# Token numbers scattered and rows gathered in the first expert layer, with the recurrence's heavy transfers placed one per chunk

### What is the reference?

```python
h = _layernorm(x, axis=-1) * (1 + ca) + sa
x = x + ga * _L0_attn_ref(h, ...)            # RWKV-6: S = diag(exp(-exp(w_t))) S + k_t^T v_t
h = _layernorm(x, axis=-1) * (1 + cb) + sb
x = x + gb * _L0_ffn_ref(h, ...)
...                                          # layer 1: linear attention, experts with top 2 of 4

def _L0_ffn_ref(h, router_w, w1, b1, w2, b2):    # 2 x 1024 tokens, D 128, F 256, 16 experts
    logits = x @ router_w
    assign = jnp.argmax(logits, axis=-1)
    w = jax.nn.sigmoid(jnp.take_along_axis(logits, assign[:, None], axis=1)[:, 0])
    hh = jnp.einsum('nd,edf->nef', x, w1) + b1
    hh = jax.nn.gelu(hh, approximate=False)
    all_out = jnp.einsum('nef,efd->ned', hh, w2) + b2
    out = jnp.take_along_axis(all_out, assign[:, None, None], axis=1)[:, 0, :]
    return (out * w[:, None]).reshape(b, s, d)
```

### Which lines change?

The DRAM table holds a token number (4 bytes) in each slot instead of a row of h. Each chunk's h is kept in DRAM by a plain store (keep_h), the token numbers are scattered to the slots, and the expert phase loads the token numbers of a tile and gathers the tile's rows of h on GpSimd, into a ring of eight buffers. The results go to a compact table of 31 x 128 rows. The zero fill of the row table is gone; the token table is zeroed by one store. The other heavy transfers of the SP queue each wait for the state of a chunk. Routing batches are of 3, 2, 2 and 1 chunks instead of 4, 2, 1 and 1, and their steps move to chunks 4 to 7; in the tail the heads are normalised before the last-but-one batch is routed. The sixteen products that count the tokens of each expert become one reduction on VectorE and one product. Some dummy products of TensorE (keep_busy) are fewer.

```diff
-SLOTS = E0 * REGION + (2 * EXTRA0 + 1) * P
-BATCHES = ((0, 4), (4, 6), (6, 7), (7, 8))
-SLABS = ((0,), (1, 2), (3, 4), (5, 6, 7))
+SLOTS = (E0 + EXTRA0) * P
+TABLE0 = E0 * REGION + (EXTRA0 + 1) * P
+BATCHES = ((0, 3), (3, 5), (5, 7), (7, 8))
...
-            sp.wait_ge(s_set, 3)
+            sp.wait_ge(s_set, 5)
             staged = t["moe1_w"].rearrange("e p n -> p e n")
             w1, w3 = t["moe_w1"].rearrange("e p n -> p e n"), t["moe_w3"].rearrange("e p n -> p e n")
+            slots = t["moe1_slots"].rearrange("(q k p) n -> k p q n", k=2, p=P)
+            h_rows = t["moe0_h"].rearrange("(b c p) n -> p b c n", b=BATCH, p=P)
+
+            def keep_h(n):
+                sp.wait_ge(s_nmod, n * 4 + 4)
+                sp.dma_start(h_rows[:, :, n, :], h_bc[:, :, n, :]).then_inc(s_hout, 16)
+
+            def stage_second(e):
+                sp.dma_start(t["moe1_w"][e, :, 2 * F1:2 * F1 + MAIN1].rearrange("p (f n) -> p f n", f=FULL1),
+                             t["moe_w2"][e, 0:MAIN1, :].rearrange("(f p) n -> p f n", p=P)).then_inc(s_w2, 16)
+
+            sp.dma_start(t["moe0_tokens"].rearrange("(p k) o -> p (k o)", p=P), zeros[:, :]).then_inc(s_table, 16)
+            sp.wait_ge(s_state, 3 * 1)
             sp.dma_start(staged[:, :, 0:F1], w3).then_inc(s_w2, 16)
+            sp.wait_ge(s_state, 3 * 2)
             sp.dma_start(staged[:, :, F1:F1 + TAIL1], w1[:, :, MAIN1:F1]).then_inc(s_w2, 16)
             sp.dma_start(staged[:, :, F1 + TAIL1:2 * F1], w1[:, :, 0:MAIN1]).then_inc(s_w2, 16)
+            keep_h(0)
+            sp.wait_ge(s_state, 3 * 3)
             for e in range(E1_LIVE):
-                sp.dma_start(t["moe1_w"][e, :, 2 * F1:2 * F1 + MAIN1].rearrange("p (f n) -> p f n", f=FULL1),
-                             t["moe_w2"][e, 0:MAIN1, :].rearrange("(f p) n -> p f n", p=P)).then_inc(s_w2, 16)
+                stage_second(e)
+            keep_h(1)
+            sp.wait_ge(s_state, 3 * 4)
             sp.dma_start(staged[0:TAIL1, :, 2 * F1 + MAIN1:],
                          t["moe_w2"][:, MAIN1:F1, :].rearrange("e p n -> p e n")).then_inc(s_w2, 16)
             sp.dma_start(staged[TAIL1:P, :, 2 * F1 + MAIN1:],
                          blank[TAIL1:P, 0:1, 0:C].to_broadcast([P - TAIL1, E1_LIVE, C])).then_inc(s_w2, 16)
-            regions = t["moe0_slots"][0:E0 * REGION, :].rearrange("(e s k p) n -> s k p e n", e=E0, k=2, p=P)
-            for g, slabs in enumerate(SLABS):
-                for s in slabs:
-                    for k in range(2):
-                        sp.dma_start(regions[s, k], blank[:, 0:1, 0:C].to_broadcast([P, E0, C])).then_inc(s_slab[g], 16)
-                if g == 1:
-                    sp.dma_start(wall[:, :, :], t["experts0"].rearrange("e p n -> p e n")).then_inc(s_wall, 16)
-            sp.dma_start(t["moe0_slots"][E0 * REGION:, :].rearrange("(q p) n -> p q n", p=P),
-                         blank[:, 0:1, 0:C].to_broadcast([P, 2 * EXTRA0 + 1, C])).then_inc(s_slab[len(SLABS) - 1], 16)
-            slots = t["moe1_slots"].rearrange("(q k p) n -> k p q n", k=2, p=P)
+            sp.dma_start(wall[:, 0:E0 // 2, :], t["experts0"][0:E0 // 2].rearrange("e p n -> p e n")).then_inc(s_wall, 16)
+            keep_h(2)
+            sp.wait_ge(s_state, 3 * 5)
+            sp.dma_start(wall[:, E0 // 2:, :], t["experts0"][E0 // 2:].rearrange("e p n -> p e n")).then_inc(s_wall, 16)
+            keep_h(3)
             for k in range(2):
+                sp.wait_ge(s_state, 3 * (6 + k))
                 sp.dma_start(slots[k], blank[:, k:k + 1, :].to_broadcast([P, SLOTS1 // T1, PAY])).then_inc(s_fill, 16)
+                keep_h(4 + k)
+            keep_h(6)
+            keep_h(7)
...
+                if i == 4:
+                    chosen(0, range(0, 6))
                     one_hot(0)
+                if i == 6:
+                    chosen(1, range(6, 10))
+                    one_hot(1)
...
-            steps(dve, front, step, (statistics, last_but_one, normalise, place_last_but_one, output, moe_input,
+            steps(dve, front, step, (statistics, normalise, last_but_one, output, place_last_but_one, moe_input,
                                      route_last))
...
-                    pool.indirect_dma_start(out=t["moe0_slots"], out_offset=bass.IndirectOffsetOnAxis(
-                        ap=slot[:, c:c + 1], axis=0), in_=h_all[:, c, :], in_offset=None).then_inc(s_sent, 16)
+                    pool.indirect_dma_start(out=t["moe0_tokens"], out_offset=bass.IndirectOffsetOnAxis(
+                        ap=slot[:, c:c + 1], axis=0), in_=tok[:, c:c + 1], in_offset=None).then_inc(s_sent, 16)
...
+                if i == 5:
                     slots_of(0)
                     send(range(0, 2))
-                if i == CHUNKS - 1:
-                    send(range(2, 6))
+                if i == 6:
+                    send(range(2, 4))
+                if i == 7:
+                    send(range(4, 6))
+                    slots_of(1)
+                    send(range(6, 8))
...
+            def load_tokens(d):
                 r = sp.value_load(row[0:1, d:d + 1], min_val=0, max_val=E0 * REGION + EXTRA0 * P)
-                sp.wait_ge(e_xt, d + 1)
-                sp.dma_start(xg[:, d, :], t["moe0_slots"][bass.ds(r, P), :]).then_inc(s_xd[d], 16)
-
-            def store(g):
-                sp.wait_ge(e_y, (g + 1) * HALF)
-                sp.dma_start(firsts[:, g * HALF:(g + 1) * HALF, :], yg[:, g * HALF:(g + 1) * HALF, :])\
-                    .then_inc(s_out[g], 16)
-
-            def store_extra(a, b):
-                sp.wait_ge(e_y, E0 + b)
-                sp.dma_start(t["moe0_slots"][AT + a * P:AT + b * P, :].rearrange("(k p) n -> p k n", p=P),
-                             yg[:, a:b, :]).then_inc(s_outd, 16)
+                sp.dma_start(xi[:, E0 + d:E0 + d + 1], t["moe0_tokens"][bass.ds(r, P), :]).then_inc(s_xi[2 + d], 16)
 
             sp.wait_ge(s_sent, 16 * TILES)
-            for g, (a, b) in enumerate(LOADS):
-                sp.dma_start(xg[:, a:b, :], firsts[:, a:b, :]).then_inc(s_x[g], 16)
+            for g, (a, b) in enumerate(((0, 4), (4, E0))):
+                sp.dma_start(xi[:, a:b], firsts[:, a:b], allow_slow_non_contiguous=True).then_inc(s_xi[g], 16)
             sp.wait_ge(s_tile, 2)
-            for d in range(EXTRA0 // 2):
+            AHEAD = 3
+            for d in range(AHEAD):
+                load_tokens(d)
+            for d in range(EXTRA0):
                 load_weights(d)
-            for d in range(EXTRA0):
-                load_x(d)
-                if d + EXTRA0 // 2 < EXTRA0:
-                    load_weights(d + EXTRA0 // 2)
-                if d >= 2 * HALF and d % HALF == 0:
-                    store(d // HALF - 2)
-            store(2)
-            store(3)
-            for a, b in ((0, 4), (4, 8), (8, 12), (12, EXTRA0)):
-                store_extra(a, b)
+                if d + AHEAD < EXTRA0:
+                    load_tokens(d + AHEAD)
+            for a, b in GROUPS0:
+                sp.wait_ge(e_y, b)
+                sp.dma_start(t["moe0_out"][a * P:b * P, :].rearrange("(k p) n -> p k n", p=P), yg[:, a:b, :])\
+                    .then_inc(s_out, 16)
...
-            for g in range(E0 // HALF):
-                pool.wait_ge(s_out[g], 16)
-            pool.wait_ge(s_outd, 16 * 4)
+            pool.wait_ge(s_hout, 16 * CHUNKS)
+            for n in range(ALL):
+                if n < E0:
+                    pool.wait_ge(s_xi[0 if n < 4 else 1], 16)
+                else:
+                    pool.wait_ge(s_xi[2 + n - E0], 16)
+                if n >= RING:
+                    pool.wait_ge(e_xt, n - RING + 1)
+                pool.indirect_dma_start(out=xg[:, n % RING, :], out_offset=None, in_=t["moe0_h"],
+                                        in_offset=bass.IndirectOffsetOnAxis(ap=xi[:, n:n + 1], axis=0))\
+                    .then_inc(s_x[n % RING], 16)
+            pool.wait_ge(s_out, 16 * len(GROUPS0))
...
+            dve.tensor_reduce(total[:, :], oh[:, :, :].rearrange("p c e -> p e c"), AX.X, ALU.add).then_inc(s_total, 1)
...
-            for n in range(TILES):
-                last = pe.matmul(bank[7][:, 0:E0], cst("ones"), oh[:, n, :], start=False, stop=(n == TILES - 1))
-            last.then_inc(s_cnt, 1)
+            pe.wait_ge(s_total, 1)
+            pe.matmul(bank[7][:, 0:E0], cst("ones"), total[:, :], start=False, stop=True).then_inc(s_cnt, 1)
...
-            for _ in range(6):
+            for _ in range(2):
```

More of the change, by code:

```diff
@@ L212, in rwkv_phase @@
                sbw_all, h_all, blank, s_fill, router, s_router, gate, s_gate1, wall, s_wall, mx, oh, idf, place,
-               slot, s_sent):
+               slot, s_sent, s_hout):
     with ExitStack() as ctx:
@@ L336, in rwkv_phase @@
         s_roh, s_rank, s_place, s_rlg, s_slot = sem("s_roh"), sem("s_rank"), sem("s_place"), sem("s_rlg"), sem("s_slot")
-        s_slab = [sem(f"s_slab{g}") for g in range(len(SLABS))]
+        tok = sb("r_tok", [P, TILES], U32)
```

(54 more changed lines are left out.)

77 lines of the change are left out of this document (36 added, 41 removed).

### What does the profiler show before the change?

How to read it: one execution, slowest core, us unless ns; L and a number is a source line. 1 busy time by engine, 2 the same in 40 slices (tenths; PEclk the granted TensorE clock), 3 DMA queues, 4 the chain that set the end, 5 groups by cost and what they waited for, 6 DMA issues and landing times.

```text
span 756.9 us, 26532 instructions
## 1 busy us (share of the span) xinstructions
PE 685.8 (91%) x10978; PEld 577.9 (76%) x10978; DVE 431.5 (57%) x1382; ACT 291.8 (39%) x971; POOL 262.3 (35%) x399
## 2 busy tenths in 40 slices
PE   5789888998959896999999999999999799999996
PEld 4466665667959794788887878787887698989995
DVE  3767875877314322658585748575766454444443
ACT  1444543443004321445544434444544244333321
POOL 2345553556440003013242514242423252222215
PEclk9779997898578997999999989999999899999999
DMA  7999999000024530000000000000040266666562
GB/s 202 295 283 333 290 286 232 3 2 20 18 69 120 148 111 15 4 11 3 18 8 20 8 20 8 20 7 22 11 143 10 82 203 220 209 210 219 196 217 62
DMA packets 83687, 82.48 MB, mean 109 GB/s; under 512 B 5600, under 2 KB 73408, under 8 KB 80624
## 3 DMA queue, kind: packets, MB, share of 16 engines
q1 hardware_dynamic: 78192, 74.00, 31.6%
q0 software_dynamic: 2912, 6.03, 2.4%
q10 hardware_dynamic: 2464, 0.76, 0.5%
HBM read 49.45 MB, written 35.64 MB: 112 GB/s over the span
## 4 chain that ended last, share of the span: by engine, by line
PE 55%; DVE 2%; DMA 1%; issue 1%; another core or an unknown queue 1%; ACT 0%; SPq 0%; POOL 0%; DVEq 0%; POOLq 0%
PE bank L1900 6%; PE quad L1758 5%; PE quad L1882 5%; PE quad L1884 5%; PE bank L1783 4%; PE pair L1720 3%; PE bank L1807 3%; PE bank L1820 2%; PE quad L1764 2%; PE pair L1721 2%; PE pair L1722 2%; PE bank L1810 2%; PE bank L1823 2%; PE pair L1745 2%; PE bank L1789 2%; DMA f_xg<-moe_slots 1%
## 5 line engine op out<-in xcount | busy, mean ns | idle before, releaser
L2157 DVE TENSOR_TENSOR h_masked<-quad,const 128x1536 f32<-128x1536 f32 (+2 forms) x66 | 112.5, 1704 | 66.4 <-PE quad L1764 44.3
L1994 ACT ACTIVATE f_sa<-quad 128x256 f32<-128x256 f32 (+1 forms) x115 | 40.2, 352 | 94.6 <-PE quad L1884 77.2
L2271 DVE TENSOR_TENSOR f_hid<-f_sa,quad 128x256 f32<-128x256 f32 (+1 forms) x115 | 43.0, 380 | 53.8 <-ACT f_sa L1994 53.2
L1882 PE MATMUL quad<-f_xT,wall 128*128 128x256 f32 (+1 forms) x190 | 51.2, 351 | 3.6 <-DVE f_hid L2271 3.6
L1900 PE MATMUL bank<-wall,f_hid 128*128 128x128 f32 x390 | 50.7, 277 | 1.1 <-DVE f_hid L2274 0.9
L1900 PEld LDWEIGHTS bank<-wall,f_hid 128*128 128x128 f32 x390 | 47.8, 192 | 3.6 <-DVE f_hid L2274 2.8
L1884 PE MATMUL quad<-f_xT,wall 128*128 128x256 f32 (+1 forms) x190 | 50.1, 346 | 0.0
L2380 POOL DMA_INDIRECT moe_slots<-g_pay,g_slot x28 | 28.4, 1013 | 58.7 <-DVE g_pay L2125 41.9
L1783 PE MATMUL bank<-h_qk,h_state 32*32 32x128 f32 x1024 | 46.3, 274 | 1.6 <-issue 1.3
L1758 PE MATMUL quad<-h_qk 32*128 32x128 f32 x1024 | 47.4, 300 | 0.0
L1971 ACT ACTIVATE h_gT<-bank 128x128 f32<-128x128 f32 x64 | 17.8, 278 | 74.2 <-PE bank L1810 74.2
(11 more groups left out here) (415 smaller groups left out, 1898.6 us busy)
## 6 DMA issues: line engine op xcount, KB each, us to landing
wall<-moe_w SPq DMA_DIRECT2D x23, 1088.0 KB, 5.0
moe_slots<-blank SPq DMA_DIRECT2D x16, 1024.0 KB, 10.1
moe_slots<-blank SPq DMA_DIRECT2D x2, 2112.0 KB, 19.5
wall<-in_experts_dram SPq DMA_DIRECT2D x1, 4120.0 KB, 20.5
e_w<-in_experts_dram SPq DMA_DIRECT2D x15, 257.5 KB, 2.7
moe_slots<-blank SPq DMA_DIRECT2D x1, 1984.0 KB, 12.9
moe_slots<-e_yg SPq DMA_DIRECT2D x7, 256.0 KB, 2.8
f_xg<-moe_slots SPq DMA_DIRECT2D x12, 132.0 KB, 4.3
```

What stands on the lines that cost most here:

```text
L1882: pe.matmul(up_bank(n, f)[:, 0:s], w[:, F1 + TAIL1 + f * P:F1 + TAIL1 + (f + 1) * P], x_of(n)[:, 0:s], start=True, stop=True)
L1994: act.activation(sa[g % 3][:, 0:s], up_bank(n, f)[:, 0:s], ACT.Silu).then_inc(f_sa, 1)
L2157: dve.tensor_tensor(masked[k % 4][:, :, a * P:z * P], quad[:, :, a * P:z * P], cst("causal")[:, None, a * P:z * P].to_broadcast([P, HPG, ( ...
L2271: dve.tensor_tensor(hid[n % 2][:, f, 0:s], sa[g % 3][:, 0:s], up_bank(n, f)[:, T1:T1 + s], ALU.mult)\
```

### What were the times without the change?

| | |
|---|---|
| median of 3 runs | 760.35 us (751.39 to 762.95) |
| the profiled execution: its time, its span | 759.06 us, 756.9 us |
| busy: PE, PEld, DVE, ACT, POOL | 685.8, 577.9, 431.5, 291.8, 262.3 us |
| bytes moved by DMA | 82.48 MB |
| state updates (DVE) of chunks 0 to 6 begin in the 2 us from | 46, 66, 86, 106, 130, 152, 174 us |
| DMA share, 20 to 40, 40 to 70, 70 to 100, 100 to 130, 130 to 140 us | 0.93, 0.97, 1.00, 1.05, 0.02 |
| granted TensorE clock, 180 to 200, 200 to 220, 220 to 240, 240 to 260 us | 0.64, 0.76, 0.67, 1.00 |

### Faster or slower?

Change in run time: +3.0%.

The kernel after the change takes 779.7 us (median of 10 runs, 772.66 to 787.64), the kernel before 756.06 us in the same comparison. The ratio is 1.0299, 95% interval 1.0256 to 1.0343: slower by 3%, and the time lies outside the forecast range of 732 to 758. The ratio rests on the fast runs of both kernels, so it is not quite the quotient of the two medians. The profiled execution after took 784.21 us with a span of 782.2 us and a mean granted clock of 0.918 (before: 756.9 us and 0.931). DMA moved 63.83 MB instead of 82.48 MB, and HBM writes fell from 35.64 to 16.98 MB. So what the change takes away is gone, and the time still grew.

What follows compares the result with a forecast made beforehand. The prediction took the kernel as a chain of stages, with GpSimd's gathers pacing the expert tiles. Terms 4 - 1 + 2.5 + 5.5 + 2 = 13 us, perhaps 2 us more, gave 745 us, between 732 and 758.

Steps and rivals of the forecast that it cites:

- GpSimd sets the pace, 0.96 us plus 0.30 us for a gather: Expert layer: 39 us for 31 tiles, about 3 us to empty the pipeline; 42 us against 43.8, so 2 us gained.
- The strongest way to the other side: Expert layer: fifteen weight loads delay gathers, tiles every 2.0 us instead of 1.26; 23 us more, 768 us; slower given 0.06.
- The input is there near 229.5: Expert layer's start: token numbers then gather, 3 us first landing, 1 us issue, 2.5 us more; input there near 229.5 us.
- I count 4 us: Recurrence chunks: 18 MB less to write and the remaining transfers spread over the chunks save 4 us.
- less 1 us for the routing: Chunks 4 to 6: the earlier routing work and token sends cost 1 us of the chunks' gain.
- The stall of chunk 4: TensorE's stop of 3.60 us in one 24 us chunk before the change, with nothing the profile shows to wait for.
- the forecast's reading of the stall: Recurrence chunks: TensorE's 3.60 us stop was read as code arriving behind the zero fill.
- 5.5 us earlier: Expert layer's start: fewer count products and dummies leave TensorE ready near 227, two-hop input near 229.5, against 234.97 before.
- 2.5 us: Routing tail: heads normalised before the last routing step shrink GpSimd's 5.69 us wait for zT by about 2.5 us.
- what the forecast summed (13 to 15 us): Whole kernel: gains of 4 - 1 + 2.5 + 5.5 + 2 = 13 us, perhaps 2 us more from smaller stalls.

### Why was the prediction wrong?

**The main cause: the inputs gathered on GpSimd.** With the gathers replaced by plain loads, which wait for no token list, and the rest of the change kept, the kernel took 757.41 us and a ratio of 1.0043 to the kernel before, where the whole change gives 779.7 us and 1.0299. So 2.6%, about 19 us (15 to 24 by the two intervals), hang on the gathers. The profiles place 11.6 us of it in the tiles: the 31 tiles took 57.1 us with gathers, 45.5 us with plain loads, 39.4 us with plain loads in the kernel that also undid the other two costs, and 43.9 us before the change. Another 4.5 us lie in the wait for the first input, which had two hops with the gathers and has one without. The rest of the 19 us is not placed.

**The step that failed: "GpSimd sets the pace, 0.96 us plus 0.30 us for a gather", 42 us in all.** The price of a gather on GpSimd was right, 0.94 plus 0.30 us. The error was to take the other engines' time as unchanged beside it. While GpSimd issued its first fourteen gathers, 17 us, VectorE fell to one copy in 11 us, idle 6.15 and then 4.74 us, ScalarE idled 6.44 us beside it, and behind that TensorE ran at half its clock. They did not wait for TensorE's work itself: the sixth tile was transposed at 250.9 us and copied at 256.3, the fourth tile's up product ended at 251.3 us and ScalarE took it up at 261.2. In the kernel before and with plain loads ScalarE takes up every tile 0.04 us after its product. So the time was lost in the handover from TensorE to the engines that wait for it; what in a run of gathers makes the handover late was not found. After the run ended the stage still went on at 1.6 us a tile (35 us from the ninth transposition to the last), with GpSimd waiting for a free buffer and, twice at the end, for a token list. A forecast from the pace of the issuing engine is a lower bound; here it was 15 us short.

**What it is not.** The strongest way to the other side named tiles every 2.0 us; the stage came out at 57.1 / 31 = 1.84 us, near that. But its cause, fifteen weight loads in the way, is not the one: the DMA engines were 0.30 busy in the worst stretch, 250 to 258 us, and with plain loads in place of the gathers the same weight loads ran and TensorE was busy in 39 of 39 us. Nor is it the token lists: with those loads left out the stage still took 54.1 us and the kernel 775.74 us (ratio 1.0273). Nor the routing order: with that of before back the ratio was 1.0318. Fewer gathers ahead, three instead of eight, made the long gaps vanish and the stage no shorter (58.9 us; kernel 777.83 us): TensorE then waited 11.7 us for gathered rows to land.

**"The input is there near 229.5": 245.42.** The forecast left the border between the two blocks of the program near 223 us, where it was, and added 6.5 us for the two hops (3 for the token numbers, 1 for the issue, 2.5 for the gather), terms for which it has no row. The hops took 9.2 us, and the border came at 236.3: the last send ended 6.3 us later than before, and from there it was 10.8 us instead of 3.3. The idle time of TensorE at the border was 13.97 us, against 6.46 before, and the trace shows a DRAIN instruction of GpSimd there that lasts 11.8 us instead of 4.3. The scattered data had left the DMA engines by 226.3 us; the completions of the scatters of 128 single words follow one another by 3.4 us and end at 234.3. With the same word sixteen times in a slot of 64 bytes the DRAIN took 4.2 us, the idle time 6.33, and the kernel 770.69 us, ratio 1.0175: 1.2%, about 9 us (3 to 16 by the intervals). The forecast had the scatter at the price of the row scatter that it replaces, which it is to issue (0.96 us) and is not to complete. The Trainium skill's page "DMA: Bandwidth & Descriptors", section "Specifications", says that transfers below 512 bytes are handled as read-modify-write and miss the line rate. The line rate no run here shows. That small writes are dear agrees with this trace for words of 4 bytes; slots of 64 bytes, below the page's bound too, complete as fast as rows of 512 (idle 6.33 and 6.46 us).

**"I count 4 us" for less traffic in the chunks, less 1 us for the routing: a loss of 2.3 us instead.** The stall of chunk 4 went, as said. But a transfer that is let go at a state starts as a burst: 1.4 MB keeps the DMA engines 0.75 busy from 64 to 71 us, TensorE then stands still for 2.43 us until 73.45, and chunk 2 takes 25.9 us; in chunk 6, at a burst of 10 us, it is the same (2.77 us, 26.0 us). In each of the stalls, that of before too, a 16 KB packet of instructions lands 1.4 to 1.6 us before TensorE goes on. So the forecast's reading of the stall, code arriving behind data, fits all three places, but it is not shown (the packets were not delayed by themselves in any run). What was drawn from it was wrong: with 18 MB less to write there were two such stalls instead of one. Without the waits for a state the stall of chunk 2 is not there and TensorE keeps its clock; chunk 2 takes 19.1 us in both profiles without the waits and 24.4 to 25.9 us in all six with them. That kernel takes 771.80 us, ratio 1.0224, and the intervals overlap (1.0149 to 1.0298 against 1.0256 to 1.0343), so a cost at the end, about 6 us, is likely and not shown. The stall of chunk 6 does not hang on the waits alone: with the waits kept and the routing steps in their old places it is not there either, and chunk 6 takes 22.3 us. The Trainium skill's page "Runtime: NRT & Kernel Launch", section "Instruction fetch mechanics", has each engine fetch its program in 16 KiB blocks by a DMA queue of its own, mostly hidden; here such a block lands 1.4 and 1.6 us before TensorE goes on from its two stops, so there it may not have been hidden.

**The smaller terms.** "5.5 us earlier" for the expert layer's start was two things, fewer products and input in two hops; from the first product to the first transpose 3.4 us were gained, and the late border took more away. "2.5 us" for the wait for zT: 0.73 us (5.69 to 4.96). The stretch from the last state update to the last send even grew by 4.0 us; in other executions of the same code there (the token lists left out, the gathers left out) it took 39 us, at a granted clock of 0.88 from 180 to 220 us, against 48.8 us at 0.70, so that growth goes with the clock of the profiled execution and is no cost of the code alone.

**What is left of the gain.** With 64-byte slots, without waits for a state and with plain loads instead of gathers and token lists the kernel took 736.84 us, ratio 0.982 (0.9728 to 0.9912). The rest of the change, the zero fill gone, one reduction for sixteen products, fewer dummies, together with inputs that wait for no routing, is thus worth 1.8% or some 14 us. That this is about what the forecast summed (13 to 15 us) is in part luck: its tiles take 39.4 us without any gather, and the forecast had 42 us with GpSimd setting the pace. That kernel doesn't route its inputs, so it shows what the three costs hide and not a version that could be used.

### What carries over to other kernels?

The issue time of an indirect transfer is not its price: price its landing too, above all where a block ends behind it or a next step loads what it wrote, and scatter no single words where slots of 64 bytes do. When work moves to an idle engine, look at what the others do while that engine runs without a pause, and compare the end of each product with the start of what waits for it; a pipeline with one feeder is bounded by the feeder's pace only if nobody else is held up by it. Spreading transfers over the stages saves nothing by itself if each one starts as a burst; here chunk 2 was 5 to 7 us shorter with the transfers let run early.

### What did the runs show of the hardware?

- The completions of indirect scatters of 128 single 4-byte words followed one another by 3.4 us, with the data long through; scatters of 64-byte slots and 512-byte rows kept up with an issue every 1.3 us.
- Fourteen gathers issued back to back by GpSimd, 17 us, went with a standstill of VectorE (6.15 and 4.74 us) and ScalarE (6.44 us) at a DMA share of 0.30, and with register steps of the SP queue of up to 0.71 us, where the median one takes 0.04 us. Two gaps of this size one behind the other, one of 6.4 to 7.1 and one of 4.5 to 5.2 us between the starts of VectorE's copies, stand in all five profiles that have gathers with a ring of eight, and in none with a ring of three or without gathers. In the same five ScalarE begins one tile's Gelu 8.3 to 10.3 us after TensorE's rows have its product done; with a ring of three the longest such delay is 1.4 us, and without gathers it is 0.04 us in every tile.
- Behind a DMA burst of 7 us TensorE stood still for 2.43 us, at the end of one of 10 us for 2.77 us. In the 8 us with the first stop the granted clock was 0.58 in the mean and in the next 9 us 0.62, and more was lost at this clock than in the stop (chunk 2 took 25.9 us against 19.1 with the transfers let go earlier).
